# Output projection of a linear-feature attention layer: three products on split operands in place of one plain product

### What does this kernel compute?

```python
def _L0_xattn_ref(values, keys, query, fm_w, fm_b, fc_w, fc_b):
    v, k, q = (_feature_map(x, fm_w, fm_b) for x in (v, k, q))   # [exp(z), exp(-z)], 32 per head, 16 heads
    scores = einsum('nqhd,nkhd->nhqk', q, k) / sqrt(256)
    attn = softmax(scores, axis=-1)
    out = einsum('nhql,nlhd->nqhd', attn, v).reshape(N, S, 16 * 32)
    return out @ fc_w.T + fc_b
...
x = x + tanh(g_xattn) * _L0_xattn_ref(ctx, ctx, _layernorm(x), ...)
x = x + tanh(g_ffn) * _L0_ffn_ref(_layernorm(x), ...)   # router logits, Sinkhorn, top 32, 16 experts
```

### What was edited?

Each tile of the normalised attention output is rounded to fp32r by ScalarE (`attn_hi`), and VectorE subtracts that from the whole to have the rest (`attn_lo`). The weight is split the same way once, in round 0, from two buffers of the expert weight ring into which it is now loaded. The projection of a tile becomes twelve products (hi x hi, hi x lo, lo x hi, four each). GpSimd normalises in place in `attn_raw`, and no longer waits for a projection to free its output; ScalarE's drain of the values waits for the split of two batches before instead of the normalisation. Two set-up tables move to memory that dies early, and the first expert's hidden buffers move from `fc_w` to unused halves of `recip_rows`. All else is unchanged.

```diff
@@ window_steps
-                ("normed", 0, 14), ("fc", 0, 14), ("x2", 1, 13), ("x2T", 1, 13), ("fc", 1, 14), ("fetch", 0, 0),
+                ("normed", 0, 14), ("parts", 0, 14), ("fc", 0, 14), ("x2", 1, 13), ("x2T", 1, 13), ("parts", 1, 14), ("fc", 1, 14), ("fetch", 0, 0),
...
-                ("fetch", 1, 0), ("fc", 0, 15), ("fc", 1, 15), ("raw", 0, 0), ("x2", 0, 15), ("raw", 0, 1), ("x2", 1, 15),
+                ("fetch", 1, 0), ("parts", 0, 15), ("fc", 0, 15), ("parts", 1, 15), ("fc", 1, 15), ("raw", 0, 0), ("x2", 0, 15), ("raw", 0, 1), ("x2", 1, 15),
@@ sync: load of the weight
-            sp.dma_start(fc_w[:, :, :], dram["fc_wT"].rearrange("(g p) d -> p g d", p=P)).then_inc(weights_in, 16)
+            for h in range(2):
+                sp.dma_start(w_in[h][:, :].rearrange("p (g d) -> p g d", g=2),
+                             dram["fc_wT"][2 * h * P:2 * h * P + 2 * P, :].rearrange("(g p) d -> p g d", p=P)
+                             ).then_inc(weights_in, 16)
@@ gpsimd: normalise_half
-                    if b >= 2:
-                        pool.wait_ge(b_filled, B_USE["fc", 1, b - 2] + 1)
                 pool.wait_ge(v_emptied, V_USE["values", h, b] + 1)
-                pool.tensor_tensor(attnT[b % 2][:, 2 * h:2 * h + 2, :], attn_raw[b % 2][:, 2 * h:2 * h + 2, :],
+                pool.tensor_tensor(attn_raw[b % 2][:, 2 * h:2 * h + 2, :], attn_raw[b % 2][:, 2 * h:2 * h + 2, :],
@@ scalar
+            def round_fc():
+                act.wait_ge(weights_in, 3 * 16)
+                for h in range(2):
+                    act.activation(fc_hi[:, 2 * h:2 * h + 2, :], w_in[h][:, :].rearrange("p (g d) -> p g d", g=2), ACT.Copy
+                                   ).then_inc(fc_hi_done, 1)
...
                 if b >= 2:
-                    act.wait_ge(normed, 2 * (b - 2) + h + 1)
+                    act.wait_ge(attn_done, T * (b - 2) + T)
...
+            def round_attn(b, t):
+                act.wait_ge(normed, 2 * b + 2)
+                if b >= 1:
+                    act.wait_ge(b_filled, B_USE["fc", t, b - 1] + 1) if not in_a(b - 1, t) else act.wait_ge(
+                        a_filled, A_USE["fc", t, b - 1] + 1)
+                act.activation(attn_hi[t][:, :, :], attn_raw[b % 2][:, :, t * P:t * P + P], ACT.Copy).then_inc(attn_hi_done, 1)
...
                     if c == 1:
                         if there(i):
                             exponents(i, 0)
+                        if there(i - 2):
+                            round_attn(i - 2, 0)
                     if c == 2:
                         if there(i + 1):
                             take_max(i + 1, 0, 0)
                         if there(i):
                             exponents(i, 1)
+                        if there(i - 2):
+                            round_attn(i - 2, 1)
...
                             take_values(i - 1, 1)
+                        if i == 0:
+                            round_fc()
@@ tensor: project
-                pe.wait_ge(normed, 2 * b + 2)
-                pe.wait_ge(weights_in, 2 * 16)
-                for g in range(G):
-                    ins = pe.matmul(bank[:, 0:D], attnT[b % 2][:, g, t * P:t * P + P], fc_w[:, g, :],
-                                    start=(g == 0), stop=(g == G - 1))
+                pe.wait_ge(attn_done, T * b + t + 1)
+                pe.wait_ge(fc_lo_done, 2)
+                for n, (a, w) in enumerate(((attn_hi, fc_hi), (attn_hi, fc_lo), (attn_lo, fc_hi))):
+                    for g in range(G):
+                        ins = pe.matmul(bank[:, 0:D], a[t][:, g, :], w[:, g, :], start=(n == 0 and g == 0),
+                                        stop=(n == 2 and g == G - 1))
@@ vector
+            def split_attn(b, t):
+                dve.wait_ge(attn_hi_done, T * b + t + 1)
+                dve.tensor_tensor(attn_lo[t][:, :, :], attn_raw[b % 2][:, :, t * P:t * P + P], attn_hi[t][:, :, :].bitcast(F32),
+                                  ALU.subtract).then_inc(attn_done, 1)
...
+            def split_fc():
+                for h in range(2):
+                    dve.wait_ge(fc_hi_done, h + 1)
+                    dve.tensor_tensor(fc_lo[:, 2 * h:2 * h + 2, :], w_in[h][:, :].rearrange("p (g d) -> p g d", g=2),
+                                      fc_hi[:, 2 * h:2 * h + 2, :].bitcast(F32), ALU.subtract).then_inc(fc_lo_done, 1)
...
                     if there(i + 1):
                         take_max(i + 1, c)
+                    if c in (1, 2) and there(i - 2):
+                        split_attn(i - 2, c - 1)
...
+                    if i == 0 and c == 2:
+                        split_fc()
```

More of the change, by code:

```diff
@@ L186, in attention_and_routing @@
         PAIRS = ((0, 1), (2, 3))
-        block_w = sb("block_w", [P, 2, P])
+        block_w = dying.take("block_w", [P, 2, P])
         block_hi = sb("block_hi", [P, 2, P], F32R)
@@ L202, in attention_and_routing @@
         sign_bias = sb("sign_bias", [P, 1])
-        add_max = sb("add_max", [P, G, KC], F32R)
+        add_max = dying.take("add_max", [P, G, KC], F32R)
         sum_into = sb("sum_into", [KC, T * G, EXP])
-        fc_w = sb("fc_w", [P, G, D])
+        fc_hi = sb("fc_hi", [P, G, D], F32R)
+        fc_lo = sb("fc_lo", [P, G, D], F32R)
         fc_bias = sb("fc_bias", [P, D])
@@ L226, in attention_and_routing @@
         attn_raw = [live.take(f"attn_raw{p}", [P, G, N]) for p in range(2)]
-        attnT = [live.take(f"attnT{p}", [P, G, N]) for p in range(2)]
+        attn_hi = [live.take(f"attn_hi{t}", [P, G, P], F32R) for t in range(T)]
+        attn_lo = [live.take(f"attn_lo{t}", [P, G, P], F32R) for t in range(T)]
         x1_out = [live.take(f"x1_out{p}", [P, T, D]) for p in range(2)]
@@ L301, in attention_and_routing @@
         normed = sem("normed")
+        attn_hi_done, attn_done = sem("attn_hi_done"), sem("attn_done")
+        fc_hi_done, fc_lo_done = sem("fc_hi_done"), sem("fc_lo_done")
         x1_done, stats2_raw, stats2_done = sem("x1_done"), sem("stats2_raw"), sem("stats2_done")
@@ L323, in attention_and_routing @@
         h_lo = [w_lo[1][:, r, :] for r in range(4)]
-        hidden = [fc_w[:, 2 * r:2 * r + 2, :].rearrange("p g d -> p (g d)") for r in range(2)]
+        hidden = [recip_rows[r][:, 2:4, :].rearrange("p g n -> p (g n)") for r in range(2)]
         out_ps = max_ps
@@ L816, in _ @@
                     take_x2(b, part)
+                elif step == "parts":
+                    round_attn(b, part)
                 elif step == "values":
@@ L1046, in route @@
                 pe.wait_ge(emptied, use)
+                pe.wait_ge(weights_in, 3 * 16)
                 pe.wait_ge(v_emptied, V_USE["x2T", t, b] + 1)
@@ L1439, in _ @@
                     add_attention(b, part)
+                elif step == "parts":
+                    split_attn(b, part)
                 elif step == "x2":
@@ L1448, in _ @@
                     dve.wait_ge(v_emptied, V_USE["values", 1, b] + 1)
-                    dve.wait_ge(b_filled, B_USE["fc", 1, b - 2] + 1)
-                    dve.tensor_tensor(attnT[b % 2][:, 2:4, :], attn_raw[b % 2][:, 2:4, :], recip_rows[b % 2][:, 2:4, :],
+                    dve.tensor_tensor(attn_raw[b % 2][:, 2:4, :], attn_raw[b % 2][:, 2:4, :], recip_rows[b % 2][:, 2:4, :],
                                       ALU.mult).then_inc(normed, 1)
```

### What did one profiled run look like?

How to read it: one execution, slowest core, us unless ns; L and a number is a source line. 1 busy time by engine, 2 the same in 40 slices (tenths; PEclk the granted TensorE clock), 3 DMA queues, 4 the chain that set the end, 5 groups by cost and what they waited for, 6 DMA issues and landing times.

```text
span 1137.6 us, 23978 instructions
## 1 busy us (share of the span) xinstructions
PE 1088.8 (96%) x9224; PEld 945.9 (83%) x9224; DVE 539.8 (47%) x1049; ACT 710.1 (62%) x1303; POOL 659.4 (58%) x665
## 2 busy tenths in 40 slices
PE   8999999999987798999999999999999999999996
PEld 7767777777766588888899999999999999999996
DVE  4556565678755654555534333333334333333332
ACT  3565656566523576777666666666666666666654
POOL 3234444443454765777786577666677567765744
PEclk9999999999999999999999999999999999999999
DMA  3122322211342423445554444443444444443423
GB/s 92 32 71 71 95 75 83 82 49 50 106 146 92 119 71 88 99 92 103 116 101 95 89 93 89 102 95 82 98 90 102 93 90 92 98 98 84 85 33 37
DMA packets 110320, 98.92 MB, mean 87 GB/s; under 512 B 12800, under 2 KB 104064, under 8 KB 110208
## 3 DMA queue, kind: packets, MB, share of 16 engines
q1 hardware_dynamic: 85632, 63.82, 19.0%
q0 software_dynamic: 24576, 33.57, 17.8%
HBM read 71.92 MB, written 25.43 MB: 86 GB/s over the span
## 4 chain that ended last, share of the span: by engine, by line
PE 54%; issue 3%; DVE 2%; ACT 1%; POOL 1%; POOLq 0%; ACTq 0%
PE ex_hidden_ps L1750 25%; PE out_ps L1758 14%; PE first_bank L1758 13%; PE ex_xT_ps L1736 2%; DVE h_lo L1714 2%; POOL out_x L1629 1%; ACT hidden L1670 0%; ACT h_hi L1678 0%; ACT o_rows L1661 0%; POOL w_lo L1610 0%; ACT hidden L1673 0%; POOLq L1550 0%; ACT w_hi L1650 0%; ACT ex_x_hi L1654 0%; ACTq L1677 0%
## 5 line engine op out<-in xcount | busy, mean ns | idle before, releaser
L1714 DVE TENSOR_TENSOR h_lo<-hidden,h_hi 128x512 fp32r<-128x512 f32 x248 | 207.9, 840 | 420.9 <-ACT h_hi L1678 420.9
L1670 ACT ACTIVATE hidden<-ex_hidden_ps,consts 128x512 f32<-128x512 f32 x224 | 153.8, 687 | 182.2 <-PE ex_hidden_ps L1750 173.6
L1610 POOL TENSOR_TENSOR w_lo<-w_in,w_hi 128x512 fp32r<-128x512 f32 x120 | 172.2, 1466 | 151.4 <-ACT w_hi L1650 151.0
L1629 POOL DMA_INDIRECT out_x<-o_rows,slot_row x128 | 206.7, 1615 | 52.2 <-issue 33.2
L1750 PE MATMUL ex_hidden_ps<-ex_x_hi,w_hi 128*128 128x512 f32 x448 | 180.7, 403 | 0.9 <-PEq L171 0.9
L1750 PE MATMUL ex_hidden_ps<-ex_x_lo,w_hi 128*128 128x512 f32 x448 | 177.0, 395 | 0.0
L1750 PE MATMUL ex_hidden_ps<-ex_x_hi,w_lo 128*128 128x512 f32 x448 | 175.1, 391 | 0.0
L1678 ACT ACTIVATE h_hi<-hidden 128x512 fp32r<-128x512 f32 x248 | 157.0, 633 | 23.6 <-ACT hidden L1670 1.5
L1758 PE MATMUL out_ps<-w_hi,h_hi 128*128 128x256 f32 x512 | 144.6, 283 | 5.9 <-DVE h_lo L1714 5.9
L1758 PE MATMUL out_ps<-w_hi,h_lo 128*128 128x256 f32 x512 | 144.7, 283 | 0.0
L1758 PE MATMUL out_ps<-w_lo,h_hi 128*128 128x256 f32 x512 | 144.6, 282 | 0.0
(11 more groups left out here) (216 smaller groups left out, 2281.1 us busy)
## 6 DMA issues: line engine op xcount, KB each, us to landing
w_in<-in_w SPq DMA_DIRECT2D x272, 128.0 KB, 2.3
recip_rows<-slot_index_scratch SPq DMA_DIRECT2D x64, 128.0 KB, 2.7
x_in<-in_x SPq DMA_DIRECT2D x16, 256.0 KB, 2.8
x_scratch<-x SPq DMA_DIRECT2D x32, 128.0 KB, 1.7
out_x<-x_out SPq DMA_DIRECT2D x16, 256.0 KB, 2.2
x_rows<-x_scratch,slot_row POOLq DMA_INDIRECT x128, 2.8
recip_rows<-in_w SPq DMA_DIRECT2D x16, 128.0 KB, 2.3
b<-in_b SPq DMA_DIRECT2D x16, 128.0 KB, 3.4
```

The costliest lines, as they stand in the source:

```text
L1610: pool.tensor_tensor(w_lo[e % 2][:, m, :], w_in[m % W_RING][:, :], w_hi[e % 2][:, m, :].bitcast(F32), ALU.subtract).then_inc(w_done, 1)
L1629: pool.indirect_dma_start(out=dram["out"], out_offset=bass.IndirectOffsetOnAxis(ap=slot_row[:, e, TS * h + t:TS * h + t + 1], axis=0), in_ ...
L1670: act.activation(hidden[q % 2][:, :], hidden_ps[f % 2][:, :], ACT.Gelu_apprx_tanh, bias=consts[:, e, m:m + 1]).then_inc(gelu_done, 1)
L1714: dve.tensor_tensor(h_lo[q % 4][:, :], hidden[q % 2][:, :], h_hi[q % 4][:, :].bitcast(F32), ALU.subtract).then_inc(h_done, 1)
```

### How fast was the old version?

| what | value |
|---|---|
| time, median of 3 runs | 1137.91 us (1137.41 to 1138.3) |
| the profiled execution's own time | 1139.39 us |
| its span | 1137.6 us |
| mean granted TensorE clock | 0.994 of full speed |
| PE busy | 1088.8 us (96%), 9224 products |
| PEld busy | 945.9 us (83%) |
| ACT busy | 710.1 us (62%) |
| POOL busy | 659.4 us (58%) |
| DVE busy | 539.8 us (47%) |

### What was predicted before the run?

TensorE was taken to set the pace in the steady attention stage. From 1137.91 us, 1 us gained in steady rounds, 1 us lost with routing and 2.4 us lost in the tail gave 1140.3 us, range 1133.5 to 1144.5.

### What happened to the run time?

New time over old: 1.0146, so slower.

The changed kernel took 1154.86 us, median of 4 runs (1149.07 to 1158.65), against 1137.66 us for the kernel before (4 runs, 1137.27 to 1138.3): ratio 1.0146 with a 95% interval of 1.0094 to 1.0199, so 17 us slower. The profiled execution took 1158.26 us with a span of 1156.4 us, and its mean granted TensorE clock was 0.977 of full speed, where it had been 0.994; it is one of the longer of the four, which took 1149.07 us at a clock of 0.989, 1151.46 at 0.986, 1158.26 at 0.977 and 1158.65 at 0.978.

What follows compares the result with a forecast made beforehand.

Steps and rivals of the forecast that it cites:

- twelve split products take TensorE less than four plain ones: Projection of each row tile: 1.43 us instead of about 1.7 us on TensorE, 0.27 us less per tile, at best 8.6 us.
- the second tile's copy delays the feature drain: Steady rounds, second tile: ScalarE's copy delays the third feature block from 166.36 to near 166.6, a loss of about 0.2 us.
- the forecast of about 1 us over 14 rounds: Steady rounds: the other tile's 0.27 us, against the second tile's loss, leaves about 1 us gained over 14 rounds.
- the weight's split costs nothing: Near the start: splitting the weights costs nothing visible beyond noise.
- The step that failed first: Rounds that also carry the routing: VectorE is fuller there, so about 1 us is taken back.
- The step that failed next: Tail of the attention stage: copy and subtraction delay the projection some 1.3 us, less 0.27, per last two batches: 2.4 us lost.
- The strongest way to the other side: Copies fall into idle time; all 28 steady tiles keep 0.27 us, 7.6 us, less the tail's 2.4: 1132.7 us; chance of faster 0.33.

### Why was the prediction wrong?

The main cause of the measured outcome: splitting the attention output put a copy on ScalarE and a subtraction on VectorE into queues whose order TensorE depends on, and at two places those queues had no room. In the rounds that also carry the routing, VectorE's subtraction delays the operations that free TensorE's banks; in the tail behind the last round, every projection waits for its parts. With both places put back to plain products, and the change kept for the first nine batches, the kernel was faster than before (ratio 0.9965, interval 0.9949 to 0.9982); with only the tail put back the ratio was 1.0048, with only the routing rounds put back 1.0081, and with the whole change 1.0146. By these ratios the tail costs about 13 us (1.0081 less 0.9965) and the routing rounds about 9 us (1.0048 less 0.9965), together a little more than the two did at once (1.0146 less 0.9965, about 21 us). That the kernel would become slower was forecast; the size was 17.2 us and not 2.4.

That twelve split products take TensorE less than four plain ones was right: 1.43 us a tile in the profile after, against about 1.7 us. So was the step that the second tile's copy delays the feature drain and eats that tile's gain: the next feature block began 1.70 us after the projection's start, where it had been 1.54 us. A steady round went from 18.46 to 18.23 us, 0.23 us less, where the forecast of about 1 us over 14 rounds has 0.07: the kernel was 1.75 us ahead by the tenth reciprocal. That the weight's split costs nothing was right too: the first reciprocal came at 55.03 us, before at 55.01.

The step that failed first: "In the rounds that also carry the routing, VectorE is fuller, and I take back about 1 us there." The loss there was 10.2 us, from 104.80 to 115.00 us between the tenth and the last reciprocal (113.35 us in a second profile with the same queues up to there). The mechanism was named, and mis-sized by nearly a factor of ten. VectorE's share there, 75% busy before the change, hides that it works without pause in stretches of several microseconds, in which each operation added delays all that stand behind it. In one such stretch the subtraction pushed back the drain of a routing transpose, and TensorE sat idle for 1.89 us in one piece, where it had been 0.20 us; the next transpose began 1.07 us later in its round. With the tail put back to plain products, leaving out the subtraction alone, with the copies and the twelve products in place, took these rounds from 112.09 to 102.74 us, below the 104.80 us before, and the whole kernel from a ratio of 1.0048 to 0.9964. Queuing it later took them to 108.17 us; how much of the price is its place and how much its length stays open, as that is not far from the scatter of these profiles and the ratio's interval (1.0006 to 1.0043) overlaps that with the old order (1.0031 to 1.0065).

The step that failed next: "copy and subtraction put some 1.3 us ahead of it, less 0.27 us, for each of the last two batches: 2.4 us lost." (Twice 1.3 less 0.27 is 2.1; the slip carries no weight here.) The tail went from 18.80 to 29.50 us. Each batch was counted once, as if the second tile's parts ran behind the first tile's products. In the queues they do not. The second tile's copy of batch 14 stands behind the drain of a transpose and began at 341.77 us, 4.7 us after the first tile's parts were done (337.05 us); the first tile's copy of batch 15 stands behind a copy of expert rows, so that its projection began 4.09 us after VectorE's normalisation, where it had been 0.61 us; the second tile's subtraction of batch 15 stands behind the first tile's residual sum. So four tiles paid, each more than the parts' own 1.3 us. From one residual sum to the next, in the profiles before and after, and in that of the run in which 28 idle products kept TensorE's clock up:

| from, to | before | after | with idle products |
|---|---|---|---|
| last reciprocal, first tile of batch 14 | 4.87 us | 6.25 us | 5.95 us |
| to the second tile of batch 14 | 3.93 us | 7.17 us | 5.69 us |
| to the first tile of batch 15 | 8.27 us | 12.53 us | 11.22 us |
| to the second tile of batch 15 | 1.73 us | 3.55 us | 3.55 us |

What the forecast left out altogether is the clock. TensorE idles in the longer waits, and the granted clock falls: from 1.00 to 0.71 over the tail, with 0.50 (1.2 GHz) in whole stretches of 5 us behind such idle time (from 340 to 355 us, after TensorE had been busy for 1.95 of the 5 us from 335). The products that end a wait then take 0.85 us for a group of four instead of 0.47 us. With the clock kept at 0.94 by idle products the tail took 26.41 instead of 29.50 us, so about 3 of its 10.7 us are the clock's in these profiles, and 7.6 us stayed with the waits (and with what the clock still lacked); in the end time the two could not be told apart (ratio 1.0117, interval 1.0092 to 1.0141). The profile is one of a longer execution: of the four of the changed kernel the shortest, 1149.07 us, had a mean clock of 0.989 and the profiled one, 1158.26 us, 0.977, so the clock's share differs from one execution to the next. The Trainium skill, on the page "TensorE: Matmul & The Clock Gate", section "HAM oscillation — how this bites in real kernels", describes the same course: waits between bursts of products throttle the array, and the next burst starts cold. This trace agrees, with waits on other engines in the place of waits on transfers.

The strongest way to the other side, that the copies fall into idle time and both tiles of a steady round keep 0.27 us, did not come about: a steady round kept 0.23 us and not 0.54, as the second tile's copy did delay the feature drain. Its tail of 2.4 us was the same mis-sized term.

What stays open: the tail's loss was not split between the order of the queues and the parts' own length, as no run moved the parts within the tail. Nor is all of the gain of the kernel that keeps the change for the first nine batches accounted for: of its 4 us its profile gives 1.78 us to the rounds up to the tenth reciprocal.

### What carries over to other kernels?

Before moving work from a pacing engine to two idler ones, look at the rounds in which those are fullest, not at their average: the question for each added operation is which operations stand behind it in its queue and who waits for them. In a tail, where nothing is left to overlap, count the added steps for every tile and in the order of each queue, and look at TensorE's clock where it begins to idle: here it fell from 1.00 to 0.71 over the tail. A change of this kind can be applied to part of the work: here it gained in the first nine batches and lost in the last seven, and the kernel that kept only the former, with the rounded weight alone in the rest, was faster than before (ratio 0.9965).

### What did the runs show of the hardware?

- The same subtraction of 128 x 512 elements took 0.69 us for the first tile of a steady round and 1.15 us for the second. The longer one began while GpSimd was adding two tiles (from 164.28 to 165.70 us, the subtraction from 165.10; again at 238.58 and 239.39 us); in the run in which it was queued later it began after that add had ended (at 166.78 us, the add until 166.08) and took 0.66 us. The Trainium skill, on the page "GPSIMD Engine Reference", section "Specifications", says that GpSimd shares its interfaces to SBUF with VectorE and collides with VectorE instructions that have two inputs there; the trace agrees, by 0.46 us on top of 0.69. Where the subtraction began first, GpSimd was the one held up: the first tile's subtraction began at 196.61 us and took its 0.69, and GpSimd's cast of 128 x 16 elements, begun at 196.64, took 0.72 us, where it had taken 0.20 in the kernel before.
- Four plain fp32 products of 256 columns took as long as about fourteen on rounded operands: about 1.7 us (1.54 and 1.83 us from the first to the next operation, in the two tiles of a round) against 0.119 us each (1.43 us for twelve).
